# A new order of the 128 work groups of an embedding-interaction kernel

**Profiler page.** How to read it: one execution, slowest core, us unless ns; L and a number is a source line. 1 busy time by engine, 2 the same in 40 slices (tenths; PEclk the granted TensorE clock), 3 DMA queues, 4 the chain that set the end, 5 groups by cost and what they waited for, 6 DMA issues and landing times.

```text
span 203.9 us, 6825 instructions
## 1 busy us (share of the span) xinstructions
PE 196.6 (96%) x2188; PEld 133.9 (66%) x2188; DVE 183.2 (90%) x193; ACT 172.0 (84%) x1640; POOL 143.9 (71%) x181
## 2 busy tenths in 40 slices
PE   7698999999999999999999999999999999999994
PEld 7696766577765774776756664885754735665993
DVE  4461999999999999999999999999999999999832
ACT  2200799999998999999989999999999999999800
POOL 5777777777777767777677877767767898895300
PEclk9969999999999999999999999999999999999999
DMA  4965687778492111111111101111111100000000
GB/s 137 319 218 150 201 259 210 235 238 259 141 307 57 27 29 27 29 26 31 29 26 29 29 8 26 32 24 29 27 23 26 21 3 2 2 3 3 3 0 0
DMA packets 11099, 16.54 MB, mean 81 GB/s; under 512 B 3752, under 2 KB 3752, under 8 KB 10936
## 3 DMA queue, kind: packets, MB, share of 16 engines
q1 hardware_dynamic: 7224, 12.17, 18.7%
q0 software_dynamic: 3840, 3.94, 9.4%
HBM read 16.10 MB, written 0.00 MB: 79 GB/s over the span
## 4 chain that ended last, share of the span: by engine, by line
PE 91%; DVE 4%; DMA 2%; issue 2%; ACT 0%; POOL 0%; DVEq 0%; POOLq 0%
PE left L678 29%; PE left L688 27%; PE zsum L702 13%; PE left L754 6%; PE left L657 5%; PE left L764 4%; PE left L668 2%; DMA rows<-tbl_dram,ids 2%; PE zsum L728 2%; PE left L640 1%; DVE prod_act L532 1%; PE left L748 1%; PE left L738 1%; PE zsum L643 1%; PE spread_more L643 1%
## 5 line engine op out<-in xcount | busy, mean ns | idle before, releaser
L483 ACT ACTIVATE prod_act<-prod_act 128x64 f32<-128x64 f32 x816 | 167.8, 647 | 15.1 <-DVE prod_act L532 15.1
L483 ACT ACTIVATION_READ_ACCUMULATOR prod_act<-prod_act 128x1 f32 x816 | 166.3, 558 | 0.0
L428 POOL DMA_INDIRECT rows<-tbl_dram,ids x120 | 114.1, 951 | 40.6 <-issue 27.5
L554 DVE TENSOR_TENSOR prod_col<-left,xt 128x1024 f32<-128x1024 f32 x59 | 69.9, 1217 | 0.3
L678 PE MATMUL left<-w,xt 64*128 64x512 f32 x276 | 68.6, 606 | 0.9 <-DVE xt L509 0.8
L688 PEld LDWEIGHTS left<-xt,w 64*128 64x128 f32 x944 | 57.4, 188 | 16.9 <-issue 7.2
L532 DVE TENSOR_TENSOR prod_act<-left,rows 128x1024 f32<-128x1024 f32 x51 | 61.1, 1216 | 1.8 <-PE left L678 1.7
L688 PE MATMUL left<-xt,w 64*128 64x128 f32 x944 | 61.5, 277 | 0.1
L678 PEld LDWEIGHTS left<-w,xt 64*128 64x128 f32 x276 | 23.0, 187 | 19.7 <-issue 8.1
L440 POOL TENSOR_TENSOR prod_pool<-prod_pool 128x512 f32<-128x512 f32 (+4 forms) x45 | 27.3, 607 | 4.9 <-DVE prod_pool L532 2.0
L702 PE MATMUL zsum<-prod_col,selector 128*32 128x256 f32 x472 | 30.6, 384 | 0.1
(11 more groups left out here) (47 smaller groups left out, 78.6 us busy)
## 6 DMA issues: line engine op xcount, KB each, us to landing
w<-pair_w_dram SPq DMA_DIRECT2D x32, 256.0 KB, 3.7
rows<-tbl_dram,ids POOLq DMA_INDIRECT x120, 2.5
w<-tbl_dram SPq DMA_DIRECT2D x4, 256.0 KB, 4.4
w<-w_top_dram SPq DMA_DIRECT2D x1, 1024.0 KB
z<-tbl_dram SPq DMA_DIRECT2D x2, 256.0 KB, 2.9
h<-tbl_dram SPq DMA_DIRECT2D x2, 256.0 KB, 5.3
w<-w_top_dram SPq DMA_DIRECT2D x1, 512.0 KB
z<-dense_t_dram SPq DMA_DIRECT2D x16, 2.0 KB
```

The source lines that it names most:

```text
L428: pool.indirect_dma_start(out=rows[:, part % ROW_BUFS, n, h, :], out_offset=None, in_=a[f"tbl_{f}"], in_offset=bass.IndirectOffsetOnAxis(a ...
L483: op = act.activation(p, p, ACT.Copy, accum_out=act_sums[:, 2 * P * (part % 2) + k:2 * P * (part % 2) + k + 1])
L554: op = dve.tensor_tensor(out, inp, other, ALU.mult)
```

**Old kernel.**

| | before |
|---|---|
| median of runs | 205.47 us |
| span of the profiled execution | 203.9 us |
| PE, busy | 196.6 us (96%) |
| VectorE, busy | 183.2 us (90%) |
| ScalarE, busy | 172.0 us (84%) |
| GpSimd, busy | 143.9 us (71%) |
| items in way C / A / D / P | 59 / 51 / 9 / 9 |
| batches of transposes | 11 |

**Computes.**

```python
e = jnp.stack([tbl_f[ids[:, f]] for f in range(32)], axis=1)   # 512 x 32 x 64, f32
i, j = np.triu_indices(32, k=1)                                  # 496 pairs
z = jnp.sum(jnp.einsum('bpd,pde->bpe', e[:, i], W) * e[:, j], axis=-1)
h = jnp.concatenate([z, dense_ctx], axis=1)                      # 512 x 512
h = jnp.maximum(h @ W_top1 + b_top1, 0.0)
h = jnp.maximum(h @ W_top2 + b_top2, 0.0)
y = h @ W_top3
```

**Modification.** The list and the order of the fetches are replaced. The counts become 66 C, 48 A, 6 D and 8 P, and the 60 row tiles are transposed in 16 batches. Nothing else differs: the helpers, buffers and semaphores are those of before.

```diff
--- before.py
+++ after.py
@@ -92,15 +92,15 @@
 ORDER = [
-    "h12-15 29A t8-11 22C 23A 1C 26C 2A r3 t0-3 27A 24C 3C 16C 14A 12C 20C 13A r4 t4-7 25A 21A 18C 11C 8C r2 15A "
-    "5C 10A 30C 28C r2 6C 9A 7A 0C +t8-12 r2 31C 19C +26D r2 +t13-15 17C 4A",
-    "22C 1C r2 29A 23A s1.26 10A r2 f0 t4-7 21A z0 28C 11C 15C r3 25A 18C 13C 9A 14A 7A r3 t0-3 3C 5C 0C 20D 31C "
-    "r2 17C 4A 12C 8C r1 27A s1.20 6C 2A 30C r6 +t8-15 19C 24C +29A 16C",
-    "r2 1C 23A 26D 25A r2 13A 21A f1 z1 22C 15A 18P s2.26 10A a0.0 a0.2 t0-7 2A 24C r1 31C 28D 16D 14A 9A r2 6C "
-    "7A 30C 19C s2.28 a0.1 s2.16 a0.3 3C 20A 17C 8C r2 5C 12A 4A 11D +t8-15 r3 0C 27A",
-    "26C 1C s2.11 r4 13A 22D 29A 23A f2 25A 21A 11P s3.22 18P z2 b0 t0-7 16D 15P 9A r2 14A 24P 10A 4A a1.3 5P 17C "
-    "31C 20P 0C 27A r2 6C 3P 8C 19C 7A r2 30C 12P 2A 28D",
-    "c0 r3 s3.16 a1.0 a1.2 a1.1 e3 y3 s3.28 b1 f3 d2 z3 a2.0 a2.1 c1 a2.2 a2.3 b2 c2",
+    "h12-15 t8-10 t11 22C 23A 1C 29C 26C 27A r3 t0-3 14A 16C 12C 20A 2C r2 3C 24A 13A r3 t4-7 18C 28A 6C 25A 0C r2 "
+    "15A 4C 9A 19C r2 11C +t5-9 7C 31C 30C r3 10C 21A 8C +13A r1 +15A 5C 17C",
+    "r3 t0-4 5C 7C 4C 14A r2 9A f0 z0 t14-15 12C 0C r3 t10-11 22C 2A 3C 20A 23A r3 t12-13 21A 19C 6C 11C 30C r2 8C "
+    "29C 25A r1 27A 17C 16C 31C r3 +t15 26C 18C 28A 10C 24A r3 +t3-8 1C",
+    "11C 7A 9A r3 t0-2 5C 3C 0C 12C r2 t13-14 4A f1 28A 13A z1 2A 10C 27A r3 r3 t9-12 22C 29C 23A 19C a0.2 14A 21A "
+    "17C 18D a0.1 s2.18 26C 20A 8C r3 30C 25A 31C 6C a0.0 +t8-15 1C 16A 15A r2 24A",
+    "1C 26P 29D a0.3 23A 11D 28A 22C s3.29 15A r1 r4 21P 18P 10D f2 13A z2 25A s3.11 b0 t0-7 2P 20A r2 8C a1.1 3P "
+    "30C 12P 24A 19C r2 9A a1.2 5P 27A a1.0 31C 0C 17C 14A s3.10 r4 c0 7D a1.3 e3 y3 4P 6C 16D",
+    "s3.7 s3.16 b1 r1 d2 f3 z3 c1 a2.0 a2.1 a2.2 a2.3 b2 c2",
 ]
@@ -181,10 +181,10 @@
 W_ORDER = [g for part, g in MAINS if part == 0]
 GATHERS = [
-    [8, 9, 10, 11, 0, 1, 2, 3, 6, 7, 4, 5],
-    [8, 9, 10, 11, 12, 13, 14, 15, 4, 5, 6, 7, 3, 0, 1, 2],
-    [8, 9, 10, 11, 12, 13, 14, 15, 4, 5, 6, 7, 0, 1, 2, 3],
-    [13, 14, 15, 8, 9, 10, 11, 12, 4, 5, 6, 7, 0, 1, 2, 3],
+    [8, 9, 11, 10, 0, 3, 2, 1, 7, 5, 4, 6],
+    [6, 9, 5, 7, 8, 4, 0, 2, 3, 1, 14, 15, 10, 11, 12, 13],
+    [3, 8, 15, 4, 0, 5, 6, 7, 1, 2, 13, 14, 11, 10, 9, 12],
+    [14, 13, 10, 15, 8, 12, 9, 11, 5, 4, 7, 6, 3, 2, 0, 1],
 ]
```

**Forecast.** The prediction took VectorE as the bound of the steady stretch: 205.5 us less 2.9 us on its path and 1.5 us at the end gives 201.1 us, with a little for waits 201.6 us, range 199.0 to 205.0 us.

**Effect.** Slower: a run takes 2.0% more time than it did.

The kernel after takes 209.87 us (209.5 to 210.93), the one before on the same chip 205.57 us. The ratio is 1.0203, with a 95% interval of 1.0177 to 1.0229: slower by about 4.2 us. The span of the profiled execution goes from 203.9 to 207.6 us.

The account below looks back on a forecast made before the run.

Parts of the forecast that it names:

- I take VectorE as the bound there: Steady stretch, 100 to 120 us: VectorE, 19.71 us busy, sets the pace; its next operation starts 1.14 us after each product.
- can hide waits: Steady stretch: TensorE's modelled busy time, 20.00 us from 100 to 120 us, may contain waits, unlike VectorE's.
- The net 2.9 us: VectorE's path: three reductions fewer take away 3.4 us, five more batches of transposes add 0.5 us.
- The seven sums: TensorE: seven selector sums more, 0.52 us each or 3.6 us, expected to fit into its hidden waits.
- five more batches of transposes: VectorE's copies of transposed tiles: only fixed cost added, about 0.15 us per copy, 0.5 us in all after overlap.
- The end: Last product to final layer's second half: 4 us instead of 7, less 1.5 us VectorE work moved ahead: 1.5 us gained.
- The strongest way to a slower end: TensorE is the true bound: its 3.6 us come on top, the end's 1.5 us go off, 207.5 us; slower had 0.15.
- The rival of late rows: New order loses time in single places where VectorE starves; leaving seven sums out changes nothing within 0.5 us; no chance given.

**Why the prediction was wrong.**

**The main cause.** TensorE bounds this kernel before and after, and the new order gives it more to do, above all seven selector sums more. With these seven left out of the new order the kernel took 207.53 us, or by the ratios 2.5 us less (1.6 to 3.4 us, an estimate from the two intervals), of the 4.2 us by which the new order is slower. With seven of the old order's sums repeated the kernel before took 208.85 us, by the ratio 2.5 us more. The rest of the loss was not tested in the new order; there it is read from the chain, which from the copy of part 0 on is 3.9 us longer. Of these, 2.3 us are five of the seven sums (the other two lie ahead of that point), 0.8 us first-layer blocks that stand alone, 0.6 us four more batches of transposes, and 0.4 us the 64-row groups, of which one more was left to do; all else is 0.1 us less.

The new order also leaves the 64-row matmuls seven times more often. Fourteen such ways there and back, added to the old order between two groups, took 209.95 us, and 205.91 us when the same tiny matmuls added no way: 0.29 us each. At that price seven would cost 2.0 us, and with the sums 4.5 us in all, close to the 4.2 us measured. That closeness is in part chance: the new order's chain comes back to a group no more often than the old one behind part 0 (17 times in both), and its blocks and batches of transposes account for 1.4 us together, not for 2.0.

**The step that failed: "I take VectorE as the bound there", and that TensorE's busy time "can hide waits".** Both engines were full (19.71 and 20.00 of 20 us), and the prediction chose the one whose durations are solid. Cutting seven of VectorE's nine reductions to almost nothing lowered its busy time from 183.2 to 176.4 us, and the kernel went from 206.03 to 205.12 us, with an interval that still touches no change. Seven selector sums repeated in the old order made it 2.5 us slower. So VectorE, though busy 99% of the stretch, did not set the pace. The net 2.9 us that the prediction took off VectorE's path, for fewer reductions and more transpose copies, were never on a path that counts: VectorE's busy time did fall, by 2.0 us, and the kernel got slower.

**The seven sums.** The prediction priced them at 0.52 us each, 3.6 us in all, and let them "fit into hidden waits". In the chain one costs 0.43 us inside a batch, and leaving seven out brought 2.5 us. The price was near, the place for them was not there.

**What was missing from the sum.** The sum had no term for TensorE's changes of kind, and charged the five more batches of transposes to VectorE alone (0.5 us). On TensorE the chain shows 0.14 us for beginning selector sums, 0.20 us on a 64-row group behind them, and 0.6 us for four more batches of transposes. The new order leaves the 64-row matmuls 37 times where the old one did so 30 times, mostly because most of its first-layer blocks stand alone between groups (four of them at 1.92 us each, where two in a row took 3.65 us). The Trainium skill, page TensorEngine Tiling (Array Packing), section Key Properties, says that changing the tiling mode, not just the tile, drains TensorE. The traces fit this: the matmuls on both sides of these surcharges differ in the tile shape that the rows give (64\*128 against 128\*32 and 128\*128), and a group behind a group of the other kind, both 64\*128, mostly takes no longer (0.86 and 0.89 us). That it is a drain, no row shows.

**The end.** Estimated at 4 us in place of 7.0 us from the last product to the final first-layer half; measured 3.8 us. That step held, but it is no gain by itself: three first-layer blocks were moved ahead of the last product, where the prediction charged their cost to VectorE (1.5 us). On TensorE they cost 1.09 us each there (2.88 us for three in a row at the old order's end), and that engine had no room.

**The strongest way to a slower end** that the prediction named was the right mechanism, TensorE as the true bound, and it gave that 207.5 us. It missed by 2.4 us, since it priced the sums alone and still took 1.5 us off for the end. The chance of 0.15 for slower was too low for two full engines of which the trace doesn't tell which one waits.

**The rival of late rows.** In the new order VectorE waits 2.4 us for rows, and the first 62 us of the chain lead through row fetches. But both orders copy the sums of part 0 at about the same moment (70.62 and 70.10 us) with 39 products done, so up to there it put the new order no later than the old one.

**What to carry to other kernels.**

When two engines are both shown full, being busy doesn't say which one sets the pace. Cut some work of one and repeat some work of the other: the one that moves the time is the bound (here 6.8 us less busy time on VectorE was worth 1.2 us at the most by its interval, 3 us more on TensorE cost 2.5 us). An order for TensorE should be priced with its changes of tile shape, not only with its matmuls, and along the chain, since the price of one such change depends on what stands behind it. And where work is gathered to save such changes, look at what the engine that takes the results has to do meanwhile: behind two blocks in a row VectorE once stood still for 1.24 us.

**What was not expected.**

A change of tile shape and back, between two groups, costs 0.29 us end to end (0.16 to 0.39 us, an estimate from the intervals), two thirds of a selector sum (0.43 us), even when the work done on the way is only 8 columns. The same tiny matmuls behind a batch were free within the interval (ratio 0.9999, 0.9969 to 1.0029).

Pairing blocks and merging lone sums, which took five changes out of the new order, made it slower still (212.04 us). In its profile VectorE ran dry for up to 1.24 us behind two blocks in a row, and rows came late behind that. The kernel before runs two such pairs without the wait, so a pair as such is not shown to be dear; what part of the loss each cause has stays open.
